# Layer norm in groups of four tiles: loads on two semaphores, one square root and reciprocal for each group, two token buffers

## The diff under test

`emit_ln` works on groups of four tiles. It issues the loads of a group and their statistics, then four aggregations, one addition of epsilon, one square root and one reciprocal on four values, and then for each tile the apply, the transposes and the copy. Loads alternate between two semaphores (`d_x`, `d_x2`), the normalised tile between two buffers of their own. The function returns an event for each tile, and the first FFN matmuls wait for the last tile of their 512 tokens.

```diff
@@ allocation and semaphores @@
+    o_lntok = al.take(2 * C * 2)
...
+    d_x2 = mksem("d_x2")
...
     def emit_ln(src_hbm, row0, ntiles, bufs, xbuf_guard, dst_off, dst_T,
-                xlntok_off, tbanks=(4, 5)):
+                tbanks=(4, 5)):
         nb = len(bufs)
+        lanes_x = (d_x, d_x2)
 
         def load(i):
             buf = sb(bufs[i % nb], C, F32)
+            ln_ = lanes_x[i % 2]
             em("scalar", lambda s, b=buf: s.dma_start(
                 out=b, in_=src_hbm[row0 + i * 128: row0 + (i + 1) * 128, :]),
-               wait=(xbuf_guard[i % nb],), inc=d_x, inc_n=16)
-            return (d_x, d_x.v)
-
-        loads = []
-        done = None
-        last_ttr = None
-        stats_ev = [None, None]
-        for i in range(ntiles + 1):
-            if i < ntiles:
-                loads.append(load(i))
+               wait=(xbuf_guard[i % nb],), inc=ln_, inc_n=16)
+            return (ln_, ln_.v)
+
+        tile_done = []
+        last_ttr = [None, None]
+        for g in range(ceil_div(ntiles, 4)):
+            tiles = list(range(g * 4, min(g * 4 + 4, ntiles)))
+            gn = len(tiles)
+            sevs = {}
+            for i in tiles:
+                ld = load(i)
                 buf = sb(bufs[i % nb], C, F32)
-                sl = i % 2
                 for k in range(nstat):
                     w = min(512, C - k * 512)
-                    em("vector", lambda v, st_=stats[sl][:, k * 6:(k + 1) * 6],
+                    em("vector", lambda v, st_=stats4[i % 4][:, k * 6:(k + 1) * 6],
                        b=buf[:, k * 512: k * 512 + w]: v.bn_stats(st_, b),
-                       wait=(loads[i],), inc=v_e)
-                stats_ev[i % 2] = (v_e, v_e.v)
-            if i >= 1:
-                j = i - 1
-                sl = j % 2
-                buf = sb(bufs[j % nb], C, F32)
-                em("vector", lambda v, m=mvs[sl], st_=stats[sl][:, :6 * nstat]:
-                   v.bn_aggr(m, st_), wait=(stats_ev[sl],), inc=v_e)
-                aggr_ev = (v_e, v_e.v)
-                em("vector", lambda v, m=mvs[sl]: v.tensor_scalar(
-                    out=m[:, 1:2], in0=m[:, 1:2], scalar1=1e-5, scalar2=None,
-                    op0=ALU.add), wait=(aggr_ev,), inc=v_e)
-                ve = (v_e, v_e.v)
-                em("scalar", lambda sc, s_=stds[sl], m=mvs[sl]: sc.activation(
-                    out=s_, in_=m[:, 1:2], func=AF.Sqrt), wait=(ve,), inc=s_e)
-                se = (s_e, s_e.v)
-                em("vector", lambda v, i_=istds[sl], s_=stds[sl]: v.reciprocal(i_, s_),
-                   wait=(se,))
-                xlntok = sb(xlntok_off, C)
-                em("vector", lambda v, o=xlntok, b=buf, m=mvs[sl], i_=istds[sl]:
+                       wait=(ld,), inc=v_e)
+                sevs[i] = (v_e, v_e.v)
+            for i in tiles:
+                em("vector", lambda v, m=mvs4[i % 4],
+                   st_=stats4[i % 4][:, :6 * nstat]: v.bn_aggr(m, st_),
+                   wait=(sevs[i],), inc=v_e)
+            aggr_ev = (v_e, v_e.v)
+            em("vector", lambda v: v.tensor_scalar(
+                out=vars4[:, 0:gn], in0=vars4[:, 0:gn], scalar1=1e-5,
+                scalar2=None, op0=ALU.add), wait=(aggr_ev,), inc=v_e)
+            ve = (v_e, v_e.v)
+            em("scalar", lambda sc, o=stdv[:, 0:gn], i_=vars4[:, 0:gn]:
+               sc.activation(out=o, in_=i_, func=AF.Sqrt), wait=(ve,), inc=s_e)
+            se = (s_e, s_e.v)
+            em("vector", lambda v, o=istdv[:, 0:gn], i_=stdv[:, 0:gn]:
+               v.reciprocal(o, i_), wait=(se,), inc=v_e)
+            for i in tiles:
+                buf = sb(bufs[i % nb], C, F32)
+                xlntok = sb(o_lntok + (i % 2) * C * 2, C)
+                em("vector", lambda v, o=xlntok, b=buf, m=mvs4[i % 4],
+                   i_=istdv[:, (i % 4):(i % 4) + 1]:
                    v.tensor_scalar(out=o, in0=b, scalar1=m[:, 0:1], scalar2=i_,
                                    op0=ALU.subtract, op1=ALU.mult),
-                   wait=(gbank[tbanks[j % 2]], last_ttr), inc=v_e)
-                xbuf_guard[j % nb] = (v_e, v_e.v)
+                   wait=(gbank[tbanks[i % 2]], last_ttr[i % 2]), inc=v_e)
+                xbuf_guard[i % nb] = (v_e, v_e.v)
...
@@ the first FFN matmuls @@
                            wait=(r if cc == 0 else None,
-                                 ln_done if cc == 0 else None,
+                                 ln_tiles[min(th * 4 + 3, NTC - 1)] if cc == 0 else None,
                                  gbank[bk] if cc == 0 else None),
```

More of the change, by code:

```diff
@@ L141, in build @@
     o_w3s = al.take(NCC * 4)
[L142 to L145, removed]
+    o_stats = al.take(4 * 12 * 4)
+    o_mv = al.take(4 * 2 * 4)
+    o_std = al.take(4 * 4)
+    o_istd = al.take(4 * 4)
+    o_lntok = al.take(2 * C * 2)
     o_nmp = al.take(2 * 4 * 4)
@@ L280, in build @@
         wready[kind] = (d_w, d_w.v)
[L282 to L285, removed]
+    stats4 = [sb(o_stats + k * 12 * 4, 12, F32) for k in range(4)]
+    mvs4 = [sb(o_mv + k * 2 * 4, 2, F32) for k in range(4)]
+    vars4 = sb(o_mv, 8, F32).rearrange("p (a b) -> p a b", b=2)[:, :, 1:2]
+    stdv = sb(o_std, 4, F32)
@@ L287, in emit_ln @@
+    istdv = sb(o_istd, 4, F32)
     def emit_ln(src_hbm, row0, ntiles, bufs, xbuf_guard, dst_off, dst_T,
-                xlntok_off, tbanks=(4, 5)):
+                tbanks=(4, 5)):
         nb = len(bufs)
+        lanes_x = (d_x, d_x2)
         def load(i):
             buf = sb(bufs[i % nb], C, F32)
+            ln_ = lanes_x[i % 2]
             em("scalar", lambda s, b=buf: s.dma_start(
                 out=b, in_=src_hbm[row0 + i * 128: row0 + (i + 1) * 128, :]),
-               wait=(xbuf_guard[i % nb],), inc=d_x, inc_n=16)
@@ L331, in emit_ln @@
                    v.tensor_scalar(out=o, in0=b, scalar1=m[:, 0:1], scalar2=i_,
                                    op0=ALU.subtract, op1=ALU.mult),
-                   wait=(gbank[tbanks[j % 2]], last_ttr), inc=v_e)
-                xbuf_guard[j % nb] = (v_e, v_e.v)
+                   wait=(gbank[tbanks[i % 2]], last_ttr[i % 2]), inc=v_e)
+                xbuf_guard[i % nb] = (v_e, v_e.v)
                 applied = (v_e, v_e.v)
-                bk = tbanks[j % 2]
+                bk = tbanks[i % 2]
@@ L345, in emit_ln @@
                 ttr = (t_tr, t_tr.v)
-                last_ttr = ttr
+                last_ttr[i % 2] = ttr
                 dstv = A[:, dst_off // 2: dst_off // 2 + NCC * dst_T].rearrange(
-                    "p (cc x) -> p cc x", x=dst_T)[:, :, j * 128:(j + 1) * 128]
+                    "p (cc x) -> p cc x", x=dst_T)[:, :, i * 128:(i + 1) * 128]
                 srcv = bankb(bk)[:, :NCC * 128].rearrange("p (cc x) -> p cc x", x=128)
@@ L352, in emit_ln @@
                 gbank[bk] = (s_e, s_e.v)
-                done = (s_e, s_e.v)
-        return done
+                tile_done.append((s_e, s_e.v))
+        return tile_done
     xlnA_ready = None
@@ L365, in attention @@
         bufs = [o_xA, o_xA + C * 4, o_x1A, o_x1A + C * 4]
-        ln_done = emit_ln(x_in, b * T, NQT, bufs, xbuf_guard, o_xlnA, T, o_P)
+        ln_tiles = emit_ln(x_in, b * T, NQT, bufs, xbuf_guard, o_xlnA, T)
+        ln_done = ln_tiles[-1]
         xlnA_ready = ln_done
@@ L716, in ffn_sweep @@
         bufs = [o_xF, o_xF + C * 4, o_x2F, o_x2F + C * 4]
-        ln_done = emit_ln(x1_hbm, t0, NTC, bufs, xbuf_guard, o_xln2, SW, o_silu)
+        ln_tiles = emit_ln(x1_hbm, t0, NTC, bufs, xbuf_guard, o_xln2, SW)
+        ln_done = ln_tiles[-1]
         def stage(kind_a, kind_b, src_off, dst_off, nin, sem_scale_a, sem_scale_b):
```

## The computation

```python
def _layernorm(x, axis=-1, eps=1e-5):
    m = jnp.mean(x, axis=axis, keepdims=True)
    v = jnp.var(x, axis=axis, keepdims=True)
    return (x - m) / jnp.sqrt(v + eps)
...
x = x + attn(_layernorm(x), w_qkv, w_proj, b_proj)    # x: (16, 2048, 1024), 16 heads of 64, causal
# ffn: h = silu(x@w1.T*s1) * (x@w2.T*s2); h = gelu(h@h1.T*s3); h = gelu(h@h2.T*s4); h@w3.T*s5
x = x + ffn(_layernorm(x), w1, w2, h1, h2, w3)        # hidden size 4096
```

## Baseline

| what | value |
|---|---|
| timed runs | 9308.56 and 9762.88 us, median 9535.72 us |
| the profiled execution | 9285.03 us, span of its slowest core (core 2) 9283.5 us |
| spans of all cores in it | 9210.2 to 9283.5 us |
| TensorE busy with matmuls | 6970.8 us, 75% |
| VectorE, ScalarE busy | 1775.1 us and 2124.7 us, 19% and 23% |
| TensorE idle ahead of the transposes of L340, until the apply of L331 | 557.1 us, 63 times |
| layer norm of the second sequence, first load to last transposes | 1982.2 to about 2121 us |
| first qkv matmuls of the first sequence on the chain that ended last | from 267.73 us |
| apply (L331) of one tile to that of the next, 7914.25 and 7922.87 | 8.62 us |
| mean granted clock 3849 to 3923, 7862 to 7948, 8180 to 8600 us | 0.50, 0.50, 0.85 |

### Its profile

One profiled execution on the slowest core, in us unless ns is written; L12 is line 12 of the kernel. 1 busy time (PEld: TensorE's weight loads), 2 busy tenths in 40 slices (PEclk: granted clock), 3 DMA queues, 4 the chain that ended last, 5 costly groups with the idle time before them and its releaser, 6 DMA issues.

```text
span 9283.5 us, 101586 instructions; the slowest of 8 cores (9210.2 to 9283.5 us)
## 1 busy us (share of the span) xinstructions
PE 6970.8 (75%) x36460; PEld 3406.9 (37%) x37120; DVE 1775.1 (19%) x3299; ACT 2124.7 (23%) x3632; POOL 192.1 (2%) x142
## 2 busy tenths in 40 slices
PE   0745555537455555499999699999699997799998
PEld 0422333324223333244444344444344443344443
DVE  2234444433344444310000110000200000200000
ACT  0044544431445544310010111010110100110000
POOL 1001000100000000000000000000000000000000
PEclk9955555559555555599999799999799998898999
DMA  5987667501000000133334333335344345333335
GB/s 78 101 84 79 67 64 69 50 32 31 19 14 10 10 10 10 30 80 75 77 77 102 98 78 77 78 75 116 84 80 77 73 77 132 68 73 63 73 77 127
DMA packets 2139545, 626.27 MB, mean 67 GB/s; under 512 B 2114224, under 2 KB 2114352, under 8 KB 2139056
## 3 DMA queue, kind: packets, MB, share of 16 engines
q1 hardware_dynamic: 1649184, 417.41, 22.7%
q0 software_dynamic: 461216, 101.00, 12.6%
q10 hardware_dynamic: 28656, 101.34, 3.3%
HBM read 269.23 MB, written 134.22 MB: 43 GB/s over the span
## 4 chain that ended last, share of the span: by engine, by line
PE 71%; ACT 8%; DVE 7%; issue 6%; DMA 6%; ACTq 1%; DVEq 1%; another core or an unknown queue 0%; POOLq 0%; SPq 0%
PE ps L785 39%; PE ps L740 10%; PE ps L485 5%; PE ps L824 4%; PE ps L542 4%; ACT arena L553 4%; PE ps L568 4%; ACT arena L522 3%; DMA arena<-x_scratch 2%; PE ps L395 2%; PE ps L619 2%; DMA qkvB<-wqkv 2%; DVE arena L556 2%; DVE arena L504 1%; PE ps L419 1%
## 5 line engine op out<-in xcount | busy, mean ns | idle before, releaser
L785 PE MATMUL ps<-arena 128*128 128x512 bf16 x16056 | 3582.6, 383 | 27.5 <-DVE arena L763 5.0
L785 PEld LDWEIGHTS ps<-arena 128*128 128x128 bf16 x16384 | 1604.0, 98 | 2006.1 <-issue 222.0
L568 PE MATMUL ps<-arena 128*128 128x65 bf16 x4352 | 442.5, 234 | 1062.0 <-ACT arena L553 682.6
L798 ACT ACTIVATE arena<-ps,arena 128x512 bf16<-128x512 f32 x512 | 352.6, 689 | 3221.9 <-PE ps L785 3221.9
L522 ACT ACTIVATE arena<-ps,arena 128x512 bf16<-128x512 f32 (+3 forms) x1280 | 799.8, 625 | 497.4 <-DVE arena L631 242.2
L740 PE MATMUL ps<-arena 128*128 128x512 bf16 x4012 | 887.1, 380 | 11.0 <-ACT arena L350 6.7
L858 DVE TENSOR_TENSOR arena<-ps,arena 128x1024 f32<-128x1024 f32 x32 | 39.2, 1225 | 4207.3 <-DMA arena<-x_scratch 4207.3
L568 PEld LDWEIGHTS ps<-arena 128*128 128x128 bf16 x4352 | 275.2, 117 | 1360.2 <-issue 1360.2
L542 PE MATMUL ps<-arena 128*128 128x128 bf16 x4352 | 713.3, 309 | 5.8 <-ACT arena L459 5.8
L485 PE MATMUL ps<-arena 128*128 128x512 bf16 (+3 forms) x1134 | 495.1, 539 | 252.7 <-ACT arena L522 228.1
L553 ACT COPY arena<-ps 128x512 bf16<-128x512 bf16 (+3 forms) x768 | 430.4, 560 | 876.0 <-PE ps L542 876.0
(11 more groups left out here) (49 smaller groups left out, 2242.5 us busy)
## 6 DMA issues: line engine op xcount, KB each, us to landing
arena<-x ACTq DMA_DIRECT2D x64, 512.0 KB, 4.1
h1B<-h POOLq DMA_DIRECT2D x32, 1024.0 KB, 15.1
h2B<-h POOLq DMA_DIRECT2D x32, 1024.0 KB, 18.9
arena<-x_scratch ACTq DMA_DIRECT2D x64, 512.0 KB, 3.9
x_scratch<-arena ACTq DMA_DIRECT2D x32, 512.0 KB, 2.8
out<-arena ACTq DMA_DIRECT2D x32, 512.0 KB, 2.9
w1B<-w POOLq DMA_DIRECT2D x8, 1024.0 KB, 17.6
w2B<-w POOLq DMA_DIRECT2D x8, 1024.0 KB, 15.5
```

Source lines behind the costliest of these rows:

```text
L568: st_=(sc_ == 0), sp=(sc_ == nsc - 1): t.matmul(o, l, r, start=st_, stop=sp),
L785: st_=(dc == 0), sp=(dc == ND - 1): t.matmul(o, l, r, start=st_, stop=sp),
L798: s1=scalev[:, oc:oc + 1]: sc.activation(out=o, in_=i_, func=AF.Gelu, scale=s1),
```

## On the chip

The edit saved 2.4% of the run time.

The changed kernel is faster: the ratio of its time to that of the kernel before is 0.9758, 95% interval 0.9698 to 0.9818, which lies across the 2% line. The median of all runs went from 9427.14 us (10 runs) to 9235.67 us (11 runs, 9063.05 to 10060.72). The medians hold all runs, but a ratio leaves out the slow ones, which are over 1.5% above the fastest of their kernel or have one die over 1% behind the other at a lower granted clock. So before stands in it with runs of 9240.2, 9244.4, 9308.6, 9326.5 and 9344.2 us, after with four of 9063.1 to 9075.2 us. The two profiled executions give a second measure. In the one of before, cores 4 to 7 had no stretch of the lower clock 0.81; their spans are 9210.2 to 9220.4 us, mean 9214.0.

A forecast was written before the change was run, and what follows sets the result against it. The prediction took a serial chain at the layer norms, not an engine, to bound the kernel. Savings of 120 us in four sweeps, 55 to 58 in the second sequence and about 1.5 a sweep made some 182, giving 9118 us, range 9055 to 9190.

The forecast's parts named there:

- bound by a serial chain: At the layer norms: load, statistics, small operations, apply, transposes and copy in series; one FFN layer norm 71.5 us while TensorE waits.
- The cost of a group of four tiles: In the layer norms: statistics until 10 to 10.9 us, small chain 2.5, rest 6.8; about 20 us where there were 34.7.
- the first sequence saves nothing: First sequence's layer norm: no saving, since TensorE waits 79.0 us for the converted weights behind it.
- the earlier start on tile 3: FFN sweeps: about 1.5 us gained a sweep, as the transposes of all tiles stand ahead of the matmuls.
- The sum of 182 us saved: Whole kernel: four sweeps' layer norms save 120 us, the second sequence's 55 to 58, plus the earlier start on tile 3.
- The way to a slower kernel: Sweeps: shorter pauses bring slow matmul stretches to all four and one more; 250 us back, about 9370 us; slower by over 2% 0.03.
- the time lost to the low clock: One stretch of the last sweep: 49 matmuls in 13.04 us instead of 10.74, some 27 times, 62 us lost.
- The range, 9055 to 9190: Whole kernel time in us around 9118; faster by over 2% 0.44, within 2% 0.53, slower by over 2% 0.03.

## Review

### Why the time fell, and why the forecast of it missed

The main cause is where the load stood. In the kernel before, ScalarE issued the load of tile i+1 only when it had come to the copy of tile i-1, and VectorE had the statistics of that load ahead of tile i's chain. From the third tile on, each tile therefore paid the load's whole time. One tile in the last sweep (core 2):

```profile
7899.15 1.01 ACT L350 COPY arena<-ps 128x1024 bf16<-128x1024 bf16 x1 [2.56 <-PE ps L340]
7899.28 0.33 ACTq L293 DMA_DIRECT2D arena<-x_scratch  x1
7902.84 1.49 DVE L310 BATCH_NORM_STATS2 arena<-arena 128x6 f32<-128x512 f32 x2 [4.99 <-DMA arena<-x_scratch]
```

From the issue of such a load to its statistics 3.3 to 3.6 us passed, and VectorE waited 36.6 us for loads in one FFN layer norm of 72 us. With nothing changed but loads issued two tiles ahead, still one in flight and one chain for each tile, the five layer norms on the path (that of the second sequence and those of the four sweeps, mean over the cores) fell from 411.5 to 236.2 us, and VectorE waited 7.4 us for loads in the last of them. With nothing changed but a second semaphore they fell to 402.4. The change as a whole brought them to 237.4. The Trainium skill, page "PSUM — Partial Sum Buffer", section "Engine vs sequencer instructions", says that ScalarE's queue is strictly first in, first out. The trace agrees, as in the last sweep each load from the third on went out about 0.1 us after the copy ahead of it had begun, and none earlier.

- **That the layer norms are bound by a serial chain while TensorE waits** held. VectorE's busy time fell by 14 us, the whole time by 159 to 175.
- **The cost of a group of four tiles, estimated at about 20 us where it was 34.7,** held: the last group of the last sweep took 19.8 us from its first load to the start of its fourth copy. In it the statistics ended 10.7 us after the first issue (estimated 10 to 10.9), the small chain took 2.2 (2.5) and the rest 6.8 (6.8). An FFN layer norm took 41.5 us from its first load (7748.73 to 7790.24), estimated at 42.
- **That the first sequence saves nothing** held: its first matmul came at 264.5 us, before at 259.3, and the wait for converted weights grew from 79.0 to 144.1 us.
- **That the earlier start on tile 3 gives about 1.5 us a sweep** agrees with the last sweep: the first FFN matmul started at 7790.24, ahead of the end of the last copy at 7791.60; before it started at 7948.47, 0.5 us behind that copy's end.
- **The sum of 182 us saved** is near: the layer norms gave 174, of which the second sequence 59 (forecast 55 to 58) and the four sweeps 115 (forecast 126 with the earlier start). The profiled cores that had no low clock differ by only 159 us, as 16 us were lost again in other stages, half of them ahead of the first qkv matmul; the lowest runs differ by 174.5.
- **The way to a slower kernel, stretches of low clock in every sweep through shorter pauses,** is not shown to have come from the change. Its profiled execution had no such stretch on any core: outside the layer norms the four sweeps took 1276.3, 1276.7, 1275.3 and 1271.7 us. Other executions of it lost time to a lower clock. That 7 of 11 timed runs were over 1.5% above the fastest after the change and 5 of 10 before is too little to tell whether shorter pauses make this more frequent.
- **The step that failed is the time lost to the low clock, which the forecast took as a fixed 62 us inside its starting time.** The 182 us were taken from about 9300 us, which fits the profiled 9285.03 and the lower of two timed runs, 9308.56. Some 62 us of the profiled time were a stretch of 358 us at a granted clock of 0.81 in cores 2 and 3. It was an accident of that execution: at the same place the six other cores had 1.00, and cores 4 to 7 ended at 9210.2 to 9220.4. The lowest two of the ten runs took 9240.2 and 9244.4 us. The runs show instead a loss that changes from one execution to the next, from nothing to 993 us. Without it the changed kernel took 9063.1 to 9075.2 us, 43 to 55 below the forecast of 9118; from 9242 the same sum gives 9060. That this comes so near is in part luck, with 159 us measured on the undisturbed cores. With it the seven other runs took 9204.33 to 10060.72 us. In the slowest of them cores 4 to 7 had a mean granted clock of 0.727 and took 10027.1 to 10058.9 us, cores 0 to 3 had 0.816 and took 9047.2 to 9071.4.
- **The range, 9055 to 9190,** holds the four runs without the loss, but it has no room for the loss itself. The median over all 11 runs is 9235.67 us, above it. That the two known runs of before were 454 us apart (9308.56 and 9762.88) was the sign.

What the change does beyond the lead of the loads only brings it back to where the lead alone ends. Inside its groups two loads in flight are worth 51 us, the chain done once 31, the second token buffer 24, each measured by undoing that part alone. Together these are 106 of the 174 us. If they add up, which no run shows, loads issued ahead inside groups of four would by themselves give 68, an estimate, where the lead in the kernel before gave 175. For a group ends with nothing under way: the next loads go out with the fourth copy, and VectorE then waits 5.2 us for the first. So the change (237.4) ends where the lead alone ends (236.2), and behind the lead with two semaphores and no groups (220.1; kernel 9039.96 to 9052.53 us in three of four runs).

### What to carry to other kernels

Where an engine both issues loads and does work, look at what stands ahead of each load in its order. Here a load behind the copy of an earlier tile was paid in full on every tile from the third on, although there were four load buffers, and a second semaphore changed little. Move the issue ahead first (two tiles here); batching small operations comes second, and should leave the next batch's loads under way at its edge. Take the starting time of a forecast from cores that ran undisturbed, by comparing the same stage across cores, and widen the range when two runs of the kernel before differ by 5%.

### What the runs showed of the hardware

- The granted clock fell to 0.81 in stretches that two neighbouring cores had nearly together. In the profiled execution of before, cores 2 and 3 had it for 358 us in the last sweep; cores 0 and 1 had it for 218 and 207 us right after their first matmuls, and their attention of the first sequence took 1754.5 and 1746.1 us against 1716.2 to 1722.5 in the others. With the small chain done for each tile again, all eight cores had it for 4.1 to 4.5 ms, but not at the same time: behind its layer norm the last sweep took 1271.9 and 1272.5 us on cores 0 and 1, and 1514.7 and 1515.7 us on cores 2 and 3. Timed runs show whole dies too: in one of 9708.68 us, cores 4 to 7 took 9689.4 to 9706.8 and the other four 9053.7 to 9059.0. What brings such a stretch on is not shown. The Trainium skill, page "TensorE: Matmul & The Clock Gate", section "Part 1: The HAM clock gate", tells of a peak-current limiter that takes a whole die to 13/16 of the full clock once three of its cores run dense matmuls and holds it while the load lasts. The level agrees, as 13/16 is 0.8125. That it comes to the whole die and stays while the load lasts does not: cores 2 and 3 had it while the two beside them had 1.00, and in the changed kernel all eight cores ran dense matmuls at 1.00 from 8300 to 8600 us.
- Two loads of 512 KB in flight land less than twice as fast. In groups of four, the fourth load's statistics started 9.2 us after the first issue with two in flight and 13.1 us with one, and the median from issue to landing on core 1 was 4.4 us against 3.6.
